# Turning modulated rows in 32 bits and splitting them into fp16 halves on the way out of the accumulators

### Which function is being tuned?

```python
x = x + ga * attn(layernorm(x) * (1 + ca) + sa)      # linear attention with a memory, 32 wide
h = layernorm(x) * (1 + cb) + sb                     # modulated rows, shift and scale per batch row
gate = softmax(h @ w_gate.T)                         # 8 experts
topk_scores, topk_idx = top_k(gate, 2)
cw = (one_hot(topk_idx, 8) * topk_scores[..., None]).sum(axis=1)
y = gelu(h @ W1[e] + b1[e]) @ W2[e] + b2[e]          # 128 -> 512 -> 128 for each expert e
x = x + gb * (y weighted by cw)
```

### What was edited?

Each modulated tile is turned back once, as 32-bit numbers. ScalarE writes the high fp16 half from the accumulators into the row buffer, and VectorE writes the low half there as the difference of the accumulators and the high half. The logits are one 32-bit product for each tile, from `H2T` and the unsplit gate weight, and ScalarE evicts them with the scale. The eps of the second norm becomes the bias of the Ln. The column totals of the route go to another accumulator bank, and route waits for another semaphore there. The tiles `HH`, `HL`, `identh` and `wgh` and the scaling of the gate weight in the setup go.

```diff
 # ScalarE, step
+                if has(p - 3):
+                    high_half(p - 3)
                 if has(r):
                     ge(act, var_ready, r + 1)
-                    nc.scalar.activation(rstd2[:, 1, :], rstd2[:, 0, :], ACT.Ln).then_inc(ln2_ln, 1)
+                    nc.scalar.activation(rstd2[:, 1, :], meanvar2[:, :, 1], ACT.Ln, bias=eps[:]).then_inc(ln2_ln, 1)
                     ge(act, ln2_ln, r + 1)
                     nc.scalar.activation(rstd2[:, 2, :], rstd2[:, 1, :], ACT.Exp, scale=-0.5).then_inc(ln2_exp, 1)
-                if has(p - 3):
-                    rows(p - 3)
...
                     ge(act, xn2_turned, r + 1)
-                    ge(act, lo_ready, r)
+                    ge(act, rows_turned, r)
...
                     last.then_inc(h2t_ready, 1)
-                    ge(act, h2t_ready, r + 1)
-                    ge(act, parts_turned, r)
-                    nc.scalar.activation(HH[:], H2T[:], ACT.Copy).then_inc(hi_ready, 1)
...
                     nc.scalar.activation(VP[:, j, :, 1:W], psV[:].rearrange("p (t d) -> p t d", d=D),
                                          ACT.Copy).then_inc(vp_ready, 1)
+                if has(r):
+                    ge(act, lg_done, r + 1)
+                    nc.scalar.activation(LGT[:, ds(r * PT * E, PT * E)], psQK[:, SEQ:SEQ + PT * E], ACT.Copy,
+                                         scale=x_scales[:, 4:5]).then_inc(lgt_ready, 1)
 # ScalarE, the copy to ROW
-                ge(act, parts_turned, s + 1)
-                nc.scalar.activation(ROW[:, ds(s * PT * 2 * D, PT * 2 * D)], psH[:].bitcast(f16), ACT.Copy).then_inc(row_ready, 1)
+                ge(act, rows_turned, s + 1)
+                nc.scalar.activation(parts(s, 0), psH[:].rearrange("p (t d) -> p t d", d=D), ACT.Copy).then_inc(hi_ready, 1)
 # VectorE
+            def low_half(s):
+                ge(dve, hi_ready, s + 1)
+                nc.vector.tensor_tensor(parts(s, 1), psH[:].rearrange("p (t d) -> p t d", d=D), parts(s, 0),
+                                        ALU.subtract).then_inc(row_ready, 1)
 # VectorE, step: behind the masking product, ahead of the Newton terms
+                if has(p - 3):
+                    low_half(p - 3)
...
-                if has(r):
-                    ge(dve, hi_ready, r + 1)
-                    nc.vector.tensor_tensor(HL[:], H2T[:], HH[:], ALU.subtract).then_inc(lo_ready, 1)
...
-                    last.then_inc(stats_link, 1)
-                    ge(dve, stats_link, q + 1)
-                    nc.vector.tensor_scalar(rstd2[:, 0, :], meanvar2[:, :, 1], LN_EPS, None, ALU.add).then_inc(var_ready, 1)
-                if has(r):
-                    ge(dve, lg_done, r + 1)
-                    nc.vector.tensor_scalar(LGT[:, ds(r * PT * E, PT * E)], psQK[:, SEQ:SEQ + PT * E], x_scales[:, 4:5], None,
-                                            ALU.mult).then_inc(lgt_ready, 1)
+                    last.then_inc(var_ready, 1)
 # TensorE, step
-                    ge(pe, lo_ready, r + 1)
+                    ge(pe, h2t_ready, r + 1)
...
                     for t in range(PT):
-                        h, l, o = HH[:, t * TOK:(t + 1) * TOK], HL[:, t * TOK:(t + 1) * TOK], SEQ + t * E
-                        mm(psQK[:, o:o + E], h, wgh[:, 0:E], start=True, stop=False)
-                        mm(psQK[:, o:o + E], h, wgh[:, E:2 * E], start=False, stop=False)
-                        last = mm(psQK[:, o:o + E], l, wgh[:, 0:E], start=False, stop=True)
+                        last = mm(psQK[:, SEQ + t * E:SEQ + (t + 1) * E], H2T[:, t * TOK:(t + 1) * TOK], wgT[:], start=True, stop=True)
                     last.then_inc(lg_done, 1)
-                    ph = psH[:].bitcast(f16)
                     for t in range(PT):
-                        for n, part in enumerate((HH, HL)):
-                            last = nc.tensor.transpose(ph[:, (2 * t + n) * D:(2 * t + n + 1) * D],
-                                                       part[:, t * TOK:(t + 1) * TOK], identh[:])
-                    last.then_inc(parts_turned, 1)
+                        last = nc.tensor.transpose(psH[:, t * D:(t + 1) * D], H2T[:, t * TOK:(t + 1) * TOK], ident[:])
+                    last.then_inc(rows_turned, 1)
 # TensorE, route
-                pe.wait_ge(row_ready, PAIRS_TO[g])
+                pe.wait_ge(hT_ready, min(PAIRS, PAIRS_TO[g] + 3))
...
-                mm(psH[:, 0:n], onesh[:], RC16[:, 0:n], start=True, stop=True).then_inc(rank_done, 1)
+                mm(psX[:, 0:n], onesh[:], RC16[:, 0:n], start=True, stop=True).then_inc(rank_done, 1)
```

More of the change, by code:

```diff
@@ L115, in build_adaln_block @@
         rstd2 = sb("rstd2", [128, 4, PT], f32)
[L116 to L119, removed]
+        eps = sb("eps", [128, 1], f32)
         LGT = sb("LGT", [128, TILES * E], f32)
@@ L194, in build_adaln_block @@
         rc_link, rc_ready, t1_ready, t2_ready = sem("rc_link"), sem("rc_ready"), sem("t1_ready"), sem("t2_ready")
-        stats_link, var_ready, ln2_ln, ln2_exp, newton_link = (sem("stats_link"), sem("var_ready"), sem("ln2_ln"),
-                                                               sem("ln2_exp"), sem("newton_link"))
+        var_ready, ln2_ln, ln2_exp, newton_link = sem("var_ready"), sem("ln2_ln"), sem("ln2_exp"), sem("newton_link")
         xn2_ready, xn2_turned, h2t_ready = sem("xn2_ready"), sem("xn2_turned"), sem("h2t_ready")
-        hi_ready, lo_ready, lg_done, lgt_ready = sem("hi_ready"), sem("lo_ready"), sem("lg_done"), sem("lgt_ready")
-        parts_turned, row_ready = sem("parts_turned"), sem("row_ready")
+        hi_ready, lg_done, lgt_ready = sem("hi_ready"), sem("lg_done"), sem("lgt_ready")
+        rows_turned, row_ready = sem("rows_turned"), sem("row_ready")
         route_step, z_ready, ez_ready, choice_ready = sem("route_step"), sem("z_ready"), sem("ez_ready"), sem("choice_ready")
@@ L303, in build_adaln_block, with parts @@
         LOCAL, MEMORY = 0, 1
+        def parts(s, k):
+            return ROW[:, ds(s * PT * 2 * D, PT * 2 * D)].rearrange("p (t k d) -> p t k d", t=PT, k=2)[:, :, k, :]
         @block.sync
@@ L416, in _ @@
             pool.wait_ge(const_ready, 3)
-            nc.gpsimd.tensor_copy(identh[:], ident[:]).then_inc(const_ready, 1)
+            nc.gpsimd.memset(eps[:], LN_EPS).then_inc(const_ready, 1)
             nc.gpsimd.memset(MEMO[:], 0.0).then_inc(const_ready, 1)
@@ L439, in _ @@
             pool.wait_ge(bnd_ready, 1)
-            nc.gpsimd.partition_all_reduce(bound_all[:, 0:3], bound[:, 0:3], 128, bass.bass_isa.ReduceOp.max).then_inc(bnd_all, 1)
+            nc.gpsimd.partition_all_reduce(bound_all[:, 0:2], bound[:, 0:2], 128, bass.bass_isa.ReduceOp.max).then_inc(bnd_all, 1)
             pool.wait_ge(bnd_all, 1)
@@ L526, in scale_weights, with high_half @@
                                      ACT.Copy, scale=f_scales[:, ds(n, 1)]).then_inc(ws_scaled, 1)
-            def rows(s):
-                ge(act, parts_turned, s + 1)
-                nc.scalar.activation(ROW[:, ds(s * PT * 2 * D, PT * 2 * D)], psH[:].bitcast(f16), ACT.Copy).then_inc(row_ready, 1)
+            def high_half(s):
+                ge(act, rows_turned, s + 1)
+                nc.scalar.activation(parts(s, 0), psH[:].rearrange("p (t d) -> p t d", d=D), ACT.Copy).then_inc(hi_ready, 1)
             def first_norm(n):
@@ L624, in last_rows @@
                 act.wait_ge(ws_ready, 2 * E + 4)
-                rows(PAIRS - 1)
+                high_half(PAIRS - 1)
             steps(act, step, route, {0: lambda: first_norm(1), 1: lambda: first_norm(2), 3: lambda: act.wait_ge(ln1_ready, 3)},
@@ L700, in _ @@
             nc.vector.tensor_reduce(bound[:, 1:2], modT[:, 4 * BATCH:5 * BATCH], AX.X, ALU.max,
-                                    apply_absolute_value=True)
+                                    apply_absolute_value=True).then_inc(bnd_ready, 1)
             statistics(0)
@@ L714, in _ @@
             dve.wait_ge(prep_mm, 1)
-            nc.vector.tensor_reduce(bound[:, 2:3], wgT[:], AX.X, ALU.max, apply_absolute_value=True).then_inc(bnd_ready, 1)
             dve.wait_ge(g_exp, 1)
@@ L767, in step @@
                     rs = links(dve, newton_link, 3 * r)
-                    rs(newton(rs, rstd2[:, 2, :], rstd2[:, 0, :], rstd2[:, 3, :]))
+                    rs(nc.vector.scalar_tensor_tensor(out=rstd2[:, 0, :], in0=meanvar2[:, :, 1], scalar=LN_EPS, in1=rstd2[:, 2, :],
+                                                      op0=ALU.add, op1=ALU.mult))
+                    rs(nc.vector.scalar_tensor_tensor(out=rstd2[:, 3, :], in0=rstd2[:, 0, :], scalar=-0.5, in1=rstd2[:, 2, :],
+                                                      op0=ALU.mult, op1=ALU.mult))
+                    rs(nc.vector.scalar_tensor_tensor(out=rstd2[:, 2, :], in0=rstd2[:, 3, :], scalar=1.5, in1=rstd2[:, 2, :],
+                                                      op0=ALU.add, op1=ALU.mult))
                     ge(dve, xn2_turned, r)
@@ L857, in route @@
```

(15 more changed lines are left out.)

### Where does the old version spend its time?

One profiled execution on the slowest core, in us unless ns is written; L12 is line 12 of the kernel. 1 busy time (PEld: TensorE's weight loads), 2 busy tenths in 40 slices (PEclk: granted clock), 3 DMA queues, 4 the chain that ended last, 5 costly groups with the idle time before them and its releaser, 6 DMA issues.

```text
span 836.0 us, 14540 instructions
## 1 busy us (share of the span) xinstructions
PE 418.4 (50%) x4184; PEld 352.3 (42%) x4185; DVE 463.5 (55%) x1076; ACT 301.1 (36%) x650; POOL 332.5 (40%) x382
## 2 busy tenths in 40 slices
PE   3644743500475500437459998213999932886000
PEld 3433633400375400326248997002988811675000
DVE  5588778500478600466138986102899901676844
ACT  2434754201486200225126765001766600443000
POOL 3550196577100577106720004773000375430773
PEclk9966876555688655568659999555999965898555
DMA  3970132111242111122213343221333321332432
GB/s 96 307 246 1 55 86 68 35 54 51 86 133 75 36 51 53 47 67 67 76 51 98 90 100 97 63 53 38 94 92 90 98 66 45 86 96 69 127 90 66
DMA packets 127357, 68.96 MB, mean 82 GB/s; under 512 B 53472, under 2 KB 122720, under 8 KB 127072
## 3 DMA queue, kind: packets, MB, share of 16 engines
q1 hardware_dynamic: 119136, 51.82, 22.7%
q0 software_dynamic: 8192, 16.79, 7.0%
HBM read 21.75 MB, written 34.90 MB: 68 GB/s over the span
## 4 chain that ended last, share of the span: by engine, by line
PE 37%; issue 22%; DVE 16%; another core or an unknown queue 12%; POOL 7%; ACT 3%; DMA 2%; DVEq 1%; ACTq 0%; SPq 0%; POOLq 0%
PE psA L1125 16%; PE psA L1113 8%; POOL ROW L492 5%; PE psV L1113 3%; PE psH L1113 3%; DVE ATT L738 2%; PE psH L1023 1%; DMA X<-in_x 1%; DVE stats L681 1%; DVE X L799 1%; POOL WST L472 1%; DVE w_bound L907 1%; DVE stats L806 1%; PE psA L1032 1%
## 5 line engine op out<-in xcount | busy, mean ns | idle before, releaser
L492 POOL DMA_INDIRECT ROW<-slot_out,POS x128 | 135.7, 1060 | 262.7 <-DMA slot_out<-VP 173.9
L1125 PE MATMUL psA<-WST,ATT 128*128 x2040 | 152.6, 226 | 79.9 <-issue 77.2
L481 POOL DMA_INDIRECT slot_rows<-ROW,POS x128 | 127.0, 992 | 155.1 <-DVE EXPT L882 109.0
L1125 PEld LDWEIGHTS psA<-WST,ATT 128*128 128x128 f16 x2040 | 130.9, 101 | 100.9 <-issue 95.6
L940 DVE TENSOR_SCALAR ATT<-ATT,f_scales 128x1024 f16<-128x1024 f32 x85 | 64.4, 757 | 167.3 <-remote 122.3
L635 ACT ACTIVATE ATT<-psA,b1T,f_scales 128x256 f32<-128x256 f32 x172 | 83.1, 564 | 111.4 <-remote 49.8
L942 DVE SCALAR_TENSOR_TENSOR ATT<-ATT,f_scales 128x1024 f16<-128x1024 f32 x85 | 109.2, 1284 | 3.0
L635 ACT ACTIVATE ATT<-psV,b1T,f_scales 128x256 f32<-128x256 f32 x84 | 42.9, 561 | 105.6 <-remote 72.6
L1113 PE MATMUL psA<-WT,WST 128*128 128x256 f16 x516 | 70.5, 286 | 15.0 <-issue 7.9
L1023 PE MATMUL psH<-ident,ATT 128*128 128x128 f32 x64 | 16.3, 402 | 106.6 <-DVE ATT L738 106.6
L1113 PEld LDWEIGHTS psA<-WT,WST 128*128 x516 | 49.4, 102 | 26.1 <-issue 18.4
(11 more groups left out here) (202 smaller groups left out, 768.9 us busy)
## 6 DMA issues: line engine op xcount, KB each, us to landing
slot_out<-VP SPq DMA_DIRECT2D x85, 128.0 KB
slot_rows<-zero SPq DMA_DIRECT2D x8, 1024.0 KB, 5.5
X<-in_x SPq DMA_DIRECT2D x8, 512.0 KB, 7.7
WST<-in_W SPq DMA_DIRECT2D x2, 2048.0 KB, 11.5
out<-X SPq DMA_DIRECT2D x16, 256.0 KB
slot_rows<-zero SPq DMA_DIRECT2D x3, 896.0 KB, 4.8
slot_rows<-ROW,POS POOLq DMA_INDIRECT x128
GA<-gate_rows SPq DMA_DIRECT2D x1, 2048.0 KB, 9.3
```

Of the source, the lines that this page charges most:

```text
L481: nc.gpsimd.indirect_dma_start(xg[g], bass.IndirectOffsetOnAxis(ap=POS[:, k * TILES + t:k * TILES + t + 1], axis=0), ROW[:, t * 2 * D:(t + ...
L492: nc.gpsimd.indirect_dma_start(YG[:, o:o + D], None, yg[g], bass.IndirectOffsetOnAxis(ap=POS[:, i:i + 1], axis=0)).then_inc(gathered[c % 2 ...
L1125: last = mm(psD[k % 2][:, h * D:(h + 1) * D], a[:, k % 2, i:i + TOK], W2S[:, ds(e * 2 * FF + b * FF + m * D, D)], start=(m == 0 and c == 0 ...
```

### What were the times without the change?

| | value |
|---|---|
| median of the runs | 836.23 us |
| profiled execution, its own time | 837.74 us |
| its span | 836.0 us |
| mean granted TensorE clock | 0.729 |
| TensorE busy | 418.4 us (50%) |
| VectorE busy | 463.5 us (55%) |
| ScalarE busy | 301.1 us (36%) |
| GpSimd busy | 332.5 us (40%) |
| attention and routing | up to about 378 us |
| two scatters during which the attention steps pause | 159 to 213 us, 287 to 336 us |

### Did it help?

The kernel now needs 0.6% more time.

Measured together on one chip, 22 runs each, the changed kernel takes 846.97 us (836.43 to 855.08) and the kernel before 840.33 us (834.06 to 845.0). The ratio is 1.006, with a 95% interval of 1.0033 to 1.0087, so the change costs 0.3 to 0.9%, about 5 us. The ratio leaves out five slow runs of the changed kernel (849.93 us and more), and its profiled execution, 850.65 us, was as slow as they were.

What follows compares the result with a forecast made beforehand. Bound by a step loop through VectorE, TensorE and ScalarE: ten exposed steps +10 us, two scatters +3 us, setup about 1 us saved, expert stage only shifted; total 848, rounded down to 847 us for slack, range 827 to 860.

Steps and rivals of the forecast that it cites:

- What was taken off the engines: Pipeline step: removing the fp16 copy and HL subtraction (0.69 us) buys little; eps addition and logit eviction leave VectorE, about 0.4 us.
- The logits' price: TensorE: 20 fp16 instructions become 8 logit passes and 4 32-bit transposes, 1.26 us, 0.55 more, ahead of HT's transposes.
- Newton: Pipeline step: VectorE's Newton starts 1.3 us later, behind HT, high half and low half; about 0.3 us regained in slack.
- the slack that was to give back 0.3 us: Pipeline step: about 0.3 us of Newton's 1.3 us later start is regained in slack.
- Two scatters start 1.4 us later behind the route: Each of two scatters waits for a masking product and a low half behind the route: 2 x 1.4 = +3 us.
- Ten exposed steps: Three or four steps before the first route, five in the second loop, two or three at the end: 10 x 1.0 = +10 us.
- The setup's 1 us: Kernel setup: the change saves about 1 us there.
- The rival, a stall shorter by 20 us: VectorE's 43.39 us stall during the scatter: shorter instruction streams cut it by 20 us in one scatter, 827 us; faster 0.24.

### Why was the prediction right about the direction and the time, and wrong about the size of the effect?

The prediction was 847 us, slower with a chance of 0.70; the kernel took 846.97 us. That agreement is partly luck. The forecast added 10.8 us to 836.23; in the runs measured side by side the old kernel took 840.33 us, and the difference is 6.6 us by the medians, 0.6% by the ratio (0.3 to 0.9%). The effect was about half of the forecast, and a base 4.1 us too low made up for it.

**Main cause.** A step of the attention pipeline is a loop: norm on VectorE, turn and products on TensorE, eviction on ScalarE, then the next Newton terms and norm. The change made it 1.26 us longer (10.81 against 9.55 us, mean of three steps) although it took work off VectorE and ScalarE, and at like granted clocks it is 1.0 to 1.5 us longer too (11.17 us at 0.62 against 10.16 at 0.66; 10.66 at 0.84 against 9.20 at 0.81). Two additions do it together: the high and the low half of the rows now stand ahead of the norm, which starts 2.23 us behind the masking product (VectorE's first instruction of a step) instead of 1.31; and the 32-bit logits take 0.81 us on TensorE instead of 0.30. With the low half left out the step was 10.13 and 10.21 us in two executions; with cheap 16-bit logits 9.84; with both edits 9.40, about the old step. So what was put on the loop cost more than what was taken off it elsewhere. In the total, longer steps added 8.4 us up to the experts' start and two later scatters 2.6; shorter pauses took back 5.4. That leaves 5.6 us at the experts' start, near the 5 to 6.6 us measured for the whole.

**What was taken off the engines was forecast to buy little: right for the step.** With both additions out the step took 9.40 us against 9.55. That kernel took 0.6% less time than the old one (836.2 against 841.8 us), but out of shorter stretches behind the scatters (73.2 and 70.6 us against 75.6 and 75.6) and not out of its steps.

**The logits' price, forecast at 0.55 us: right.** From the first logit product to the next pair's transposes 1.28 us pass, 0.75 before, 0.53 more. But it counts only in the new order. Put alone into the old kernel, the 32-bit logits left the step at 9.40 us. In two of its three steps TensorE had idle time ahead of them and ScalarE's HT eviction (the one from psX, for the next step) waited for ScalarE's own earlier work, not for TensorE; in the other one, at a granted clock of 0.68, it waited 0.48 us for TensorE. At full clock these steps took 9.35 and 9.09 us, against 9.28 in the old kernel. In the new order the norm, and with it all of TensorE's chain, comes later, and HT waits for TensorE in every free step (0.67, 0.68 and 0.68 us). The forecast had this term in the right place, but a price of 32-bit logits that holds in both orders doesn't exist here.

**Newton (the last terms of the norm's 1/sqrt on VectorE) 1.3 us later, about 1.0 net of slack, a step: nearly right, and somewhat small.** The forecast had the low half end near 238.4 us; the old Newton starts at 236.95, so its own working gives 1.45 us. Measured by the masking product, the norm came 0.92 us later, and with the logits the step grew by 1.46 us there and by 1.26 us in the mean of three; the slack that was to give back 0.3 us was not there.

**Two scatters start 1.4 us later behind the route: right.** The traces show 1.35 and 1.22 us. With the low half left out the first started 1.23 us behind the start of the route's last instruction, instead of 2.57; in the old kernel it was 1.23 as well.

**Ten exposed steps, +10 us: this step of the prediction failed.** By stretches the trace shows +2.85 us up to the masking product behind the first route, +4.73 in the second loop, and only +0.81 behind the second scatter, where two or three steps had been counted: +8.4 in place of 10. The setup's 1 us was not saved either; step 1's masking product stands at 35.9 us in both kernels.

**The pauses gave 5.4 us back, which the prediction didn't have.** From the start of a scatter to the first free step behind it the old kernel takes 75.61 and 75.56 us, the new one 72.16 and 73.63. Two steps lie hidden in there, and their greater length costs nothing: what ends the pause is GpSimd's scatter. With half of its indirect DMAs the window from step 8 to step 10 was 44.88 us instead of 74.45, for the same work of the other engines, and the experts started 60.6 us earlier. How much of the 5.4 us belongs to the new program isn't settled. The changed kernel without the low half showed 18.8 and 13.5 us between the last indirect DMA and the next free step in two executions. Yet all four such stretches of the two kernels in the old order (75.6, 75.6, 78.6, 77.2 us) are longer than nine of the ten of kernels in the new order with full scatters (70.4 to 75.3, and one of 78.6), which speaks for a part of it. Nothing was run that isolates it.

**The rival, a stall shorter by 20 us, 827 us:** the traces show no such jump between programs with full scatters; the stretches from a scatter's start to the next free step differ by 8.1 us at most. That the stall is for instructions arriving late is argued, not shown: VectorE's waits of 16.64 and 18.51 us are ended by no instruction of this core, the trace has an instruction DMA queue beside the scatter's, and the lengths follow the scatter. Against it speaks that queue's own record: during the first scatter of the changed kernel it has two packets, at 182 and 217 us, while VectorE's waits end at 179.90 and 201.59. The Trainium skill says in "Runtime: NRT & Kernel Launch", section "Instruction fetch mechanics", that a taken branch whose target lies outside the loaded pages forces a DMA fetch before execution goes on; the two waits stand in the first turn of a loop, ahead of its jump back, and waits of 27.39 and 18.79 us of the second pause in steps written out behind the loop, so that rule alone would not explain them. The statement of the Trainium skill in the same section that crossing a block's boundary is mostly hidden doesn't hold in this stretch, if these waits are fetches.

**Leaving out the low half** shortened the steps by 0.6 to 0.7 us without a lower median (848.2 and 847.1 us). A part of the reason is in the test itself: it zeroes the low halves with one GpSimd memset of 6.50 us, during which VectorE's norm took 6.61 us instead of 1.11 and, in the second execution, 6.08. Step 3 came 4.2 and 4.5 us later for it. So this test shows what the low half costs in a step, and not what it costs in the total.

**Open:** the kernel with 16-bit logits alone took 832.6 us in four runs, 1.2% less than the old one, although its steps are 0.3 us longer than the old kernel's. Shorter stretches behind the scatters (71.3 and 70.4 us) save some 9 us in its profiled execution, and its experts start 3.1 us earlier than the old kernel's; but that execution was the slowest of the four, 842.2 us, so no trace shows the gain. Open too is the expert stage: its code is the same, and it took 456.4 us in the old kernel's profiled execution and 463.8 in the changed one's.

### What carries over to other kernels?

Price an operation by its place on the loop that closes a pipeline step, not by the engine time that a change saves: here VectorE and ScalarE lost 7.5 and 10.7 us of work and the kernel got slower, because two short operations moved in front of the norm that everything waits for. An operation that costs next to nothing in one order (32-bit logits in the old kernel, at full clock) can cost most of its length in another, so test the parts alone and together. See what a test's own edit adds: the memset that came with leaving out the low half made step 3 some 4 us later by itself. Before you multiply a gain or loss a step by the number of steps, take out those that are hidden behind something of fixed length, and read the landmarks at either end of it.

### What did the runs show of the hardware that was not expected?

While GpSimd issues indirect DMAs back to back (one each 1.27 us), the other engines' programs hardly advance: in 74.45 us VectorE does 14.67 us of work, and with half of the DMAs the same work takes 44.88 us. The length varied by 5 us between two executions of one program.

VectorE's norm of four 128x128 tiles took 6.61 us, and not 1.11, while a GpSimd memset of 6.50 us ran (6.08 us in a second execution).

TensorE's granted clock went with its idle time ahead of the turn, though not strictly: idle times of 1.92 us were followed by products at full clock in the kernel with both edits and at half clock in the one without the low half (1.35 and 2.59 us for the attention products). In the old kernel's step from 236.36 the idle time ahead of the turn was 1.36 us, the granted clock 1.00 of full speed (2.4 GHz), and the attention products took 1.34 us up to the psV products; in the changed kernel's steps from 239.08 and 249.74 it was 2.33 and 2.38 us, the clock 0.84, as a mean over stretches at 2.4 and at 1.2 GHz, and the same products took 2.36 and 2.58 us. The window of the old kernel's step at full clock, then of the changed one's:

```profile
236.36:245.64 9.28, 6.87 (x77) 5.58 (x74) 7.58 (x33) 8.29 (x21) 0.00 (x0) 1.00 0.43 120
```

```profile
239.08:249.74 10.66, 8.33 (x65) 7.55 (x64) 7.33 (x31) 7.25 (x19) 0.00 (x0) 0.84 0.36 105
```

Full clock didn't shorten the old step (9.28 against 9.20 us for its neighbour, in which the attention products took 2.58 us), as VectorE and ScalarE held it; with both edits, where TensorE is on the loop, it did: 8.42 against 9.96 and 9.81 us.
